# One more slot, later projection weights, and two tiles of the last item but one ahead in the output of an attention block on eight cores

**Profile.** The page is one execution under the profiler, slowest core; times in us unless marked ns, Lnnn a source line. Parts: engine busy times, 40 slices in busy tenths (PEclk is TensorE's granted clock), DMA queues, the critical chain, the costliest instruction groups (busy, mean ns, idle before and its releaser), DMA issues.

```text
span 1055.5 us, 11756 instructions; the slowest of 8 cores (1038.2 to 1055.5 us)
## 1 busy us (share of the span) xinstructions
PE 851.8 (81%) x3890; PEld 519.8 (49%) x3890; DVE 745.8 (71%) x827; ACT 789.0 (75%) x1062; POOL 650.7 (62%) x647
## 2 busy tenths in 40 slices
PE   0045778888898888988888898888989999999950
PEld 0023445555555555555555455555555657655520
DVE  2154778797888787888788697878878553766750
ACT  0666788897989797989798888979896542568840
POOL 4377777768787777777777777786867200334410
PEclk9996899998999898999899989989987888889985
DMA  9999999999999999999999999999997252799998
GB/s 281 331 339 343 338 342 336 343 337 341 340 348 337 340 332 343 339 340 341 340 338 342 340 338 345 339 343 337 338 341 238 81 160 84 225 297 286 342 356 322
DMA packets 25468, 330.48 MB, mean 313 GB/s; under 512 B 2624, under 2 KB 3648, under 8 KB 5824
## 3 DMA queue, kind: packets, MB, share of 16 engines
q1 hardware_dynamic: 25408, 329.73, 93.1%
HBM read 296.17 MB, written 33.55 MB: 312 GB/s over the span
## 4 chain that ended last, share of the span: by engine, by line
PE 31%; DMA 27%; ACT 19%; issue 7%; POOL 6%; DVE 4%; POOLq 0%; SPq 0%; DVEq 0%; ACTq 0%
DMA slots<-item 25%; ACT slots L479 11%; PE ps L1276 9%; PE ps L937 7%; POOL slots L363 6%; PE ps L1041 4%; ACT slots L507 4%; PE ps L1237 2%; DVE slots L633 2%; DMA wp_n<-w_proj 2%; ACT L507 1%; PE ps L1017 1%; DVE slots L695 1%; PE ps L1033 1%; PE ps L953 1%
## 5 line engine op out<-in xcount | busy, mean ns | idle before, releaser
L479 ACT ACTIVATE slots<-slots 128x4096 uint8<-128x4096 f32 x128 | 476.2, 3734 | 32.7 <-DMA slots<-item 32.7
L363 POOL TENSOR_TENSOR slots<-slots 128x2048 f32<-128x2048 f32 x95 | 430.4, 4536 | 86.3 <-DMA slots<-item 70.5
L633 DVE TENSOR_REDUCE slots<-slots 128x256 f32<-128x2048 f32 (+1 forms) x128 | 361.3, 2827 | 35.5 <-POOL slots L363 35.4
L937 PE MATMUL ps<-slots 128*128 128x512 f32 x512 | 267.9, 659 | 2.9 <-POOL slots L405 2.9
L937 PEld LDWEIGHTS ps<-slots 128*128 128x128 f32 x512 | 98.8, 208 | 94.6 <-issue 93.8
L507 ACT ACTIVATE slots<-ps,neg_max 128x256 f32<-128x256 f32 x256 | 118.7, 490 | 31.9 <-DVE neg_max L687 17.6
L953 PE MATMUL ps<-slots 128*128 128x256 f32 x512 | 136.4, 400 | 5.4 <-POOL slots L405 5.4
L953 PEld LDWEIGHTS ps<-slots 128*128 128x128 f32 x512 | 96.8, 198 | 47.1 <-issue 32.3
L687 DVE TENSOR_REDUCE neg_max<-ps 128x4 f32<-128x1024 f32 x64 | 78.1, 1220 | 47.0 <-PE ps L990 46.6
L898 DVE TENSOR_TENSOR slots<-slots,ps 128x1024 f32<-128x1024 f32 x64 | 77.7, 1219 | 26.9 <-ACT ps L609 24.9
L990 PE MATMUL ps<-slots 32*128 32x256 f32 x512 | 75.2, 412 | 25.6 <-ACT slots L507 14.2
(11 more groups left out here) (103 smaller groups left out, 963.9 us busy)
## 6 DMA issues: line engine op xcount, KB each, us to landing
slots<-item SPq DMA_DIRECT2D x139, 2048.0 KB, 18.8
out<-slots SPq DMA_DIRECT2D x14, 2048.0 KB, 28.4
out<-slots SPq DMA_DIRECT2D x8, 512.0 KB, 19.5
slots<-w_qkv_t SPq DMA_DIRECT2D x1, 3072.0 KB, 27.8
wp_n<-w_proj SPq DMA_DIRECT2D x1, 1024.0 KB, 22.1
con<-tables SPq DMA_DIRECT2D x1, 460.0 KB, 3.4
```

The lines of the kernel that those rows point to most:

```text
L363: pool.tensor_tensor(paired_rows[m % 2].rearrange("p (a r w) -> p a r w", r=2, w=W), rows[:, :, 0:2, :], rows[:, :, 2:4, :], ALU.add)\
L479: act.activation(junk[:, n % 2, :], slots[:, s, :], ACT.Square, bias=slots[:, s, 0:1], scale=-1.0, accum_out=sumsq[:, b % 2, t:t + 1]).the ...
L633: dve.tensor_reduce(dst, src, AX.XY, ALU.add).then_inc(pooled_done, 1)
L937: last = pe.matmul(bank(lc), lhsT=pooled[:, t, lc * P:(lc + 1) * P], rhs=w_t[:, t, 0:2 * TD], start=(t == 0), stop=(t == TILES - 1), skip_ ...
```

**Starting point.**

| what | before |
| --- | --- |
| time, median of 2 | 1045.59 us (1045.0 to 1046.17) |
| the profiled execution | 1057.33 us, span of its slowest core 1055.5 us |
| spans of the 8 cores | 1038.2 to 1055.5 us |
| PE, DVE, ACT, POOL busy | 81%, 71%, 75%, 62% |
| DMA moved | 330.48 MB, 313 GB/s over the span |
| chain that ended last | PE 31%, DMA 27%, ACT 19%, issue 7%, POOL 6%, DVE 4% |

**Computes.**

```python
def layer(x, w_qkv, temperature, w_proj, bn_gamma, bn_beta):
    xr = groupnorm(x, 32).reshape(b, c, 16, 4, 16, 4).mean(axis=(3, 5))
    q, k, v = split(einsum('bchw,oc->bohw', xr, w_qkv), 3)
    q, k, v = to_heads(q), to_heads(k), to_heads(v)
    attn = softmax(einsum('bhld,bhmd->bhlm', l2norm(q), l2norm(k)) * temperature)
    out = einsum('bhlm,bhmd->bhld', attn, v)
    out = resize(out, (b, 256, 64, 64), method='bilinear')
    out = einsum('bchw,oc->bohw', out, w_proj)
    mean, var = out.mean(axis=(0, 2, 3)), out.var(axis=(0, 2, 3))
    return x + (out - mean) * rsqrt(var + 1e-5) * bn_gamma + bn_beta
```

**Modification.** The stream of tiles gets 6 slots in place of 5, and there are 11 in all in place of 10, the room coming from a smaller DMA scratch area. Six of the last item's tiles stay. The output begins with two tiles of the last item but one, read again into freed memory; they are projected and split ahead of the last item's end. The projection weights are read after the last tile, once as they are and once transposed by the host; the 16 transposes on TensorE at the start go. BatchNorm columns are made for pairs of tiles. Fourteen of the fifteen products that only keep TensorE busy (keep_warm) go, and orders on all engines shift.

```diff
-STREAM, SLOTS = 5, 10
+STREAM, SLOTS = 6, 11
 
 VALUES_FIRST = (0, TILES - 1)
 COUNTED = TILES - 1
 
 KEPT_FROM = TILES - STREAM
-ORDER = [(1, t) for t in range(KEPT_FROM, TILES)] + [(1, t) for t in range(KEPT_FROM)] \
-    + [(0, t) for t in range(KEPT_FROM, TILES)] + [(0, t) for t in range(KEPT_FROM)]
+EARLY = 2
+KEPT = range(EARLY, EARLY + STREAM)
+ORDER = [(0, t) for t in range(EARLY)] + [(1, t) for t in range(KEPT_FROM, TILES)] \
+    + [(1, t) for t in range(EARLY)] + [(0, t) for t in range(KEPT_FROM, TILES)]
 TILE_OF = [t for _, t in ORDER[:TILES]]
-SLOT_OF = [((B - 1) * TILES + t) % STREAM for t in range(KEPT_FROM, TILES)] \
-    + list(range(STREAM, SLOTS))
+SLOT_OF = list(range(STREAM, STREAM + EARLY)) \
+    + [((B - 1) * TILES + t) % STREAM for t in range(KEPT_FROM, TILES)] \
+    + list(range(STREAM + EARLY, SLOTS))
 SLOT_OF += SLOT_OF[:len(ORDER) - SLOTS]
...
-        low32 = o_sb[:, :, :].rearrange("p c n -> p (c n)")[:, 0:3 * P]
-        low_rest = con[:, 0:3 * P]
+        low32_late = o_sb[:, :, :].rearrange("p c n -> p (c n)")[:, 0:3 * P]
+        rest_late = con[:, 0:3 * P]
+
+        low32_early, rest_early = late[:, 16384:16384 + 3 * P], late[:, 16896:16896 + 3 * P]
+
+        bn_squares = o_sb[:, :, :].rearrange("p c n -> p (c n)")[:, 3 * P:3 * P + 2 * B]\
+            .rearrange("p (k n) -> p k n", k=2)
+
+        def low32(i):
+            return low32_early if i < EARLY else low32_late
+
+        def low_rest(i):
+            return rest_early if i < EARLY else rest_late
...
-            return [k for k in (2 * i + 1, 2 * i + 2) if k < TILES]
+            return [2 * i, 2 * i + 1] if 1 <= i < TILES // 2 else []
...
             sp.dma_start(con[:, :], consts).then_inc(con_landed, 16)
             load(0, 0)
             load(0, 1)
-            sp.dma_start(wp_n[:, :, :], w_proj.rearrange("(o p) n -> p o n", p=P)).then_inc(wp_landed, 16)
             load(0, 2)
             sp.dma_start(w_t, w_qkv_t.rearrange("(j p) n -> p j n", p=P)).then_inc(w_landed, 16)
             for b in range(B):
                 for t in range(3 if b == 0 else 0, TILES):
                     load(b, t)
+            sp.dma_start(wp_t[:, :, :], w_proj_t.rearrange("(c p) n -> p c n", p=P)).then_inc(wp_t_landed, 16)
+            sp.dma_start(wp_n[:, :, :], w_proj.rearrange("(o p) n -> p o n", p=P)).then_inc(wp_n_landed, 16)
...
             sp.wait_ge(pooled_done, (B - 1) * TILES + LAST_PAIRED[-1] + 1)
-            reload(STREAM)
+            reload(0)
             sp.wait_ge(qk_done, B * LC)
-            reload(STREAM + 1)
-            reload(STREAM + 2)
+            reload(1)
+            reload(EARLY + STREAM)
             sp.wait_ge(squared, B * TILES)
             sp.wait_ge(scored, B * ROUNDS)
-            reload(STREAM + 3)
+            reload(EARLY + STREAM + 1)
+            sp.wait_ge(split, EARLY)
             sp.wait_ge(cov_done, B)
-            reload(STREAM + 4)
+            reload(EARLY + STREAM + 2)
...
@@ gpsimd @@
             chunk_stats(b, 2)
             chunk_spread(b, 2)
             normalise_chunk(b, 2)
+            split_low(0)
+            split_low(1)
...
-            split_low(0)
-            bn_power([0])
-            split_low(1)
+            bn_power([0, 1])
...
@@ scalar @@
             copy_attention(a)
-            copy_attention(b)
-            copy_gram(b)
...
             low_copy(0)
             low_copy(1)
+            copy_gram(b)
+            copy_attention(b)
...
@@ vector @@
+            dve.wait_ge(wp_n_landed, 16)
+
+            def bn_columns(ks, n):
+
+                both = ps[:, n:n + 2, :]
+                dve.wait_ge(bn_product, ks[-1] + 1)
+                cols = slice(ks[0], ks[-1] + 1)
+                dve.tensor_copy(bn_cols[:, cols, :], both[:, :, P:P + EXTRA])
+                for j, k in enumerate(ks):
+                    blocks = both[:, j, 0:2 * (P + EXTRA)].rearrange("p (k n) -> p k n", k=2)
+                    last = dve.tensor_tensor_reduce(
+                        out=bn_junk[:, j, :].rearrange("p (k n) -> p k n", k=CC),
+                        in0=blocks[:, :, 0:P],
                         in1=wp_n[:, TILE_OF[k], :].rearrange("p (k n) -> p k n", k=CC),
                         scale=1.0, scalar=0.0, op0=ALU.mult, op1=ALU.add,
-                        accum_out=bn_within[:, k:k + 1]).then_inc(bn_read, 1)
-                    dve.drain()
-                    dve.tensor_tensor_reduce(
-                        out=bn_junk[:, 1, 0:B], in0=bn_cols[:, k, 1:], in1=bn_cols[:, k, 1:],
-                        scale=1.0, scalar=0.0, op0=ALU.mult, op1=ALU.add,
-                        accum_out=bn_between[:, k:k + 1])
-                    dve.drain()
-                cols = slice(ks[0], ks[-1] + 1)
+                        accum_out=bn_within[:, k:k + 1])
+                last.then_inc(bn_read, len(ks))
+                dve.drain()
+                dve.tensor_tensor(bn_squares, bn_cols[:, cols, 1:], bn_cols[:, cols, 1:], ALU.mult)
+                dve.drain()
+                dve.tensor_reduce(bn_between[:, cols], bn_squares, AX.X, ALU.add)
...
-            bn_columns([0], [7])
+            bn_columns([0, 1], 6)
             for i in range(len(ORDER)):
                 s = SLOT_OF[i]
                 dve.wait_ge(x_landed[s], place_loads(i))
                 for u in range(UNITS):
                     if u == 1 and bn_group(i):
-                        bn_columns(bn_group(i), [4, 5])
+                        bn_columns(bn_group(i), 4)
...
@@ tensor @@
-            pe.wait_ge(wp_landed, 16)
-            for n in range(2 * CC):
-                cc, g = divmod(n, 2)
-                for o in range(4):
-                    last = pe.transpose(bank(3 + n)[:, o * P:(o + 1) * P],
-                                        wp_n[:, 4 * g + o, cc * P:(cc + 1) * P], ident)
-                last.then_inc(wp_turned, 1)
-            pe.wait_ge(wp_copied, 2 * CC)
...
+                if c == B - 2:
+                    pe.wait_ge(cov_added, B - 1)
+                if c == B - 1:
+                    pe.wait_ge(low_copied, EARLY)
...
+            def project(i):
+
+                own, o = ORDER[i]
+                pe.wait_ge(wp_t_landed, 16)
+                pe.wait_ge(att_copied, B - OWN + own + 1)
+                wait(pe, added, (i - 2) * UNITS)
+                wait(pe, low_copied, i)
+                for w, row in enumerate(WINDOWS):
+                    for cc in range(CC):
+                        last = pe.matmul(bank(project_bank(i))[:, w * P:(w + 1) * P],
+                                         lhsT=att[:, own, cc, row * LOW:row * LOW + P],
+                                         rhs=wp_t[:, cc, o * P:(o + 1) * P], start=(cc == 0),
+                                         stop=(cc == CC - 1), skip_group_check=True)
+                last.then_inc(low_done, 1)
+
+            def upsample(i, u):
+
+                for blk in (2 * u, 2 * u + 1):
+                    for part in range(PARTS):
+                        w = WINDOW_OF[blk]
+                        last = pe.matmul(bank(blk), lhsT=low_parts(i)[part][:, w * P:(w + 1) * P],
+                                         rhs=up[:, blk * 8:(blk + 1) * 8, :], start=(part == 0),
+                                         stop=(part == PARTS - 1))
+                last.then_inc(upsampled, 1)
...
             turn_e(a, 2)
             scores(a, 3)
+            turn_qk(b)
+            scores(b, 0)
             mix(a, 2)
-            turn_qk(b)
-            keep_warm(3, 0)
-            scores(b, 0)
             turn_e(a, 3)
+            mix(a, 3)
             scores(b, 1)
-            mix(a, 3)
-            keep_warm(3, 6)
             turn_output(a)
-            keep_warm(2, 6)
             turn_e(b, 0)
             position_mean(a)
             scores(b, 2)
+            gram_product(a)
+            turn_e(b, 1)
             mix(b, 0)
-            turn_e(b, 1)
-            gram_product(a)
             scores(b, 3)
+            turn_e(b, 2)
             mix(b, 1)
-            turn_e(b, 2)
             covariance(a)
             mix(b, 2)
+            turn_back(a)
             turn_e(b, 3)
-            turn_back(a)
+            project(0)
             mix(b, 3)
-            keep_warm(3, 0)
             turn_output(b)
-            keep_warm(2, 0)
+            keep_warm(1, 0)
+            project(1)
             position_mean(b)
+            gram_product(b)
             turn_back(b)
-            gram_product(b)
-
-            def project(i):
-
-                own, o = ORDER[i]
-                pe.wait_ge(att_copied, B - OWN + own + 1)
-                wait(pe, added, (i - 2) * UNITS)
-                wait(pe, low_copied, i)
-                for w, row in enumerate(WINDOWS):
-                    for cc in range(CC):
-                        last = pe.matmul(bank(6)[:, w * P:(w + 1) * P],
-                                         lhsT=att[:, own, cc, row * LOW:row * LOW + P],
```

(164 more changed lines are left out.)

5 lines of the change are left out of this document (removed).

**Forecast.** DMA bounds reading, TensorE the last two items' attention, and bytes moved the output. Savings of 3 (reading), 6 (output) and 8 (attention) sum to 17 us, from 1045.6 to 1028 us; range 1014 to 1041 us.

**After the run.** Run time went down by 1.1%.

The changed kernel takes 0.9886 of the time of the kernel before, with a 95% interval of 0.9863 to 0.9910: 1040.14 us against 1052.02 us in the medians of the timed runs, some 12 us less. The forecast was 17 us less. It started from 1045.6 us, which is the median of the first two of the 42 runs of the kernel before; the 42 lie between 1044.0 and 1061.2 us. Beside the experiments it took 1056.9 us, so times are compared as ratios to the kernel before in the same comparison.

A forecast was written before the change was run, and what follows sets the result against it.

The forecast's parts named there:

- the term for the attention: Attention of the last items: less warming on TensorE and two first projections moved forward, counted together as 8 us saved.
- the term for the output: Output stage: six tiles stay instead of five, so one 2 MB reload leaves, about 6 us at 340 to 366 GB/s.
- Reading, 3 us from moving 1 MB of weights behind the stream: Head of the tile stream: 1 MB of projection weights leaves it, saving 3 us at 335 to 340 GB/s.
- the sixth slot bought no rate: Reading stream: a sixth slot was to buy no rate, since the queue is full already.
- BatchNorm in pairs, set aside as under 1 us: Start of output: pairs take some small VectorE operations off it, under 1 us, left out of the sum.
- The way to the other side: Last 60 us of attention: clock falls from 0.81 to 0.50, costing 37 us, ending at 1066; slower by over 2%: 0.04.

**Why the size was wrong: the warming took no time, and stores ended sooner than forecast.**

The change made the kernel 1.14% faster, some 12 us (9 to 14 by the interval); the forecast was 17 us. The main cause of the gain is the output stage, from the first BatchNorm scaling to the end: 152.5 us before, 140.3 us after (medians of the eight cores in the traces). Its engine part did not change (115.1 and 115.5 us). The stage ends when the last store has landed, and the stores behind the last add fell from 36.3 to 25.6 us. The stage moves 44.4 MB in place of 47.1: its DMA share times its length fell from 136.3 to 128.6 us, and the rest of its time, in which the DMA engines idle, from 15.6 to 11.4 us. The largest single part of the gain is the one 2 MB reload that the eleventh slot saves: with one reload left out of the kernel before, that kernel took 0.9931 of its time (0.9890 to 0.9973), 7 us less, with the engine part of its output unchanged at 115.0 us.

The sum came as near as it did by luck: the term for the attention was 8 us where the traces show none, and the term for the output was 6 us where they show 12.

- **Reading, 3 us from moving 1 MB of weights behind the stream: the step held.** The 121st square ends 3.7 us sooner than before (778.1 against 781.8 us); the 16 transposes at the start went with the weights and were not tried apart. From the 9th square to the 121st both kernels take 700 us, so the sixth slot bought no rate, as forecast. In the changed kernel the two weight loads (2 MB) moved back to the head cost 0.8% (0.9965 of the kernel before in place of 0.9886), 8 us, which makes some 4 us per MB; at 340 GB/s it would be 3. The intervals (0.9934 to 0.9997, 0.9863 to 0.9910) leave room for 2 to 14 us for the 2 MB. The Trainium skill, "HBM Reference", section Specifications (TRN2), gives about 358 GB/s for a core when both of a pair stream. The 340 GB/s of this stream, at a DMA share of 1.00, lie 5% under that, and the measured rate is the one that prices a byte here.

- **Output, 6 us from one reload less: the mechanism held, and the stage gave twice that.** The reload is worth 7 us by the run that left it out. The rest of the 12.2 us was not in the sum. BatchNorm in pairs, set aside as under 1 us, lets the first tile pass without a group in its midst: its four stores take 4.9 us in place of 8.7, and the stage is 3.1 us shorter than with the old groups (140.9 against 144.0 us on one chip). It gives 1.4 us of that back before the first scaling, so 1.7 us net, which the timed runs do not resolve (0.9878 of the kernel before with the old groups, 0.9886 with pairs). Some 2.5 us of the stage (146.5 us with one reload less in the kernel before, 144.0 us in the changed kernel with the old groups) belong to the rest of the change, the two tiles put first and the six kept; that share was not tried by itself, and is no larger than the spread of the cores in one trace.

- **Attention, 8 us from the warming left out and two projections moved: this step failed.** From the 121st square to the first scaling the kernel before took 105.8 us and the changed kernel 106.8 (medians of cores): nothing was gained, and without the 1.4 us that the pairs put there it would be some 0.4 us. (The piece from the last square on fell from 62.8 to 60.7 us, but the new order of ScalarE puts a table load and four exponentials ahead of the last square.) The forecast took busy time for time on the path: it saw TensorE busy for 14.9 us of 15 and counted most of the warming's 9.2 us. With the warming alone left out of the kernel before, a core at full clock took 62.88 us from its last square to its first scaling, against 62.75 us with it, although TensorE was busy for 54.1 us in place of 59.2. The products filled waits and cost nothing. What they did was to hold the clock: with them six of eight cores had 1.00 throughout; in that run seven of eight had a mean granted clock of 0.74 to 0.85 and took 70.0 to 76.2 us, five of them with 20.5 us at 0.50 and the rest at 1.00, and the kernel was 0.6% slower (1.0061, 1.0026 to 1.0095). What the two projections alone are worth was not tried.

- **The way to the other side, a lower clock without the warming: real, and smaller than it was priced.** It was priced at 37 us, by a clock that falls from 0.81 to 0.50 for 60 us. But six of the eight cores of the kernel before had 1.00 through the attention; the 0.81 is that of the slowest core, which held it from the last square to the first scaling, with the warming in place. In the kernel before the lower clock costs about 7 us per core (70.1 against 62.8 us). In the changed kernel, with one warming call left, all eight cores have time at 0.50 (half of 2.4 GHz) in that piece: six have 3 to 7 us of it and took 60.2 to 61.3 us, two have 24 us and took 68.1 us. In the execution profiled those two finished at 1028.5 and 1028.6 us, before the slowest core (1032.3 us), which was one of the six. The Trainium skill, in "TensorE: Matmul & The Clock Gate", Part 1, names a gate that passes half of the pulses or all, and beside these two a third state, 13 pulses in 16 (81.2%), to which a limiter takes a whole die. The held 0.81 of the kernel before agrees with that figure, but on two of the die's four cores only: cores 4 and 5 had it, cores 6 and 7 had 1.00. Which of the reordered steps keeps the clock up was not isolated.

By the traces, then, the terms are 4 us for reading, none for attention (1 us the other way) and 12 for output, in place of 3, 8 and 6. That sums to 15; the cores' median in the two traces fell by 14 us (1042.1 to 1027.9 us), and the timed ratio says 9 to 14 us. One execution of each kernel was traced, and the difference between these is small beside the spread of the cores in either (1038.2 to 1055.5 us, 1024.4 to 1032.3 us).

**What to carry to other kernels.**

A matmul that only fills a wait appears in the busy time, and can appear in the chain of waits, as if it cost time (two groups of six of these products, 1.8 us each, stand in that chain on the slowest core before); price its removal by the wait that it fills, and look at the granted clock around it. Where a stage ends by stores, a transfer taken out of it is worth its bytes (6 to 8 us for 2 MB here), and an earlier first store can shorten it too (3 us by the traces): the engines' part may stay as long as it was (115 us here) while the end moves by 12 us. Cut the span where the bound changes, at points after which both kernels have the same work left, and compare the pieces core by core, at like clock; a point that the new order has moved past some work shows a gain that is none (2 us here).

**What the runs showed of the hardware.**

The granted clock differed between the eight cores of one execution that all ran the same program: without warming, one core held 1.00 through the attention of the last item and finished it in 62.9 us, while seven had means of 0.74 to 0.85 and took 70 us or more. With the slowest core as the metric, a core that loses its clock can cost the kernel that core's time. A mean of 0.81 can be two things. In the kernel before, two cores of one die held 0.81 in every stretch of this piece while the other two had 1.00; in the changed kernel, two cores at a mean of 0.82 had 44 us at 1.00 and 24 us at 0.50. Only the rows of short stretches tell these apart.

Two executions can also read at different rates: between 400 and 790 us the kernel before read at 339 to 341 GB/s, and the two kernels made from it by a small edit, which ran beside the experiments, at 331 to 338 GB/s; their last square ended at 835 to 836 us in place of 826. What makes that difference was not tried.
